# Second-layer features rounded in two parts, their low half kept on VectorE, linear low half in front of the mask product

## What was changed

In the steps whose next step is of the second layer (k = 1 and 2 of each turn), ScalarE now rounds the features in two parts, the first two of the three tiles ahead of the last one, and takes the next linear layer's rounding between the first and the second ReLU instead of behind everything. VectorE does the linear layer's low half ahead of the mask product, then the mask product, the features' low half of two tiles, the addition of the two masked sides, and the features' low half of the third tile, which GpSimd did before. TensorE waits for the low half of the third tile in front of the matmul that reads it. In the first layer the wait for the low half now stands in front of each high x low matmul, in both products. One wait more at the end of network one covers the last loads of `x_res`.

```diff
--- before.py
+++ after.py
@@ -309,6 +309,7 @@
             for s in range(STREAMS):
                 sp.wait_ge(x_loaded[s], 16 * (iters + 1))
                 sp.wait_ge(adj_loaded[s], 16 * (iters + 1))
+                sp.wait_ge(res_loaded[s], 16 * iters)
 
         @block.tensor
         def _(pe):
@@ -870,7 +871,7 @@
         w_hi_ready, w_lo_ready = sem("w_hi_ready"), sem("w_lo_ready")
         half_ready, ones_ready = sem("half_ready"), sem("ones_ready")
         o_ready, oT_psum, hT_ready = sem("o_ready"), sem("oT_psum"), sem("hT_ready")
-        hT_rest_ready = sem("hT_rest_ready")
+        hT_most_ready, hT_most_lo_ready = sem("hT_most_ready"), sem("hT_most_lo_ready")
         hT_hi_ready, hT_lo_ready = sem("hT_hi_ready"), sem("hT_lo_ready")
         adjT_ready, sides_done = sem("adjT_ready"), sem("sides_done")
         wh_psum, wh_hi_ready, wh_lo_ready = sem("wh_psum"), sem("wh_hi_ready"), sem("wh_lo_ready")
@@ -989,11 +990,12 @@
                               hT_hi[s][:, ot], hT_lo[s][:, ot]) for ot in range(KT)]
                     high_pass(pe, ps_wh[:, n % 2, m, :], pairs)
                     low_high_pass(pe, ps_wh[:, n % 2, m, :], pairs)
-                    if m == 0:
-                        pe.wait_ge(hT_lo_ready, after(it, k, 1, 1))
-                        if layer == 1:
-                            pe.wait_ge(hT_rest_ready, after_group(it, group_of(k), 1, 1))
-                    last = high_low_pass(pe, ps_wh[:, n % 2, m, :], pairs)
+                    if layer == 1:
+                        pe.wait_ge(hT_most_lo_ready, after_group(it, group_of(k), 1, 1))
+                    for ot, (a_hi, _, _, b_lo) in enumerate(pairs):
+                        if layer == 0 or ot == KT - 1:
+                            pe.wait_ge(hT_lo_ready, after(it, k, 1, 1))
+                        last = pe.matmul(ps_wh[:, n % 2, m, :], a_hi, b_lo, start=False, stop=(ot == KT - 1))
                 last.then_inc(wh_psum, 1)
 
             def linear(it, k, b):
@@ -1087,13 +1089,18 @@
                 if k % STEPS < STREAMS:
                     act.activation(hT_hi[k % STREAMS], ps_oT_tiles, ACT.Relu).then_inc(hT_hi_ready, 1)
                     return
+                hi, most = hT_hi[k % STREAMS], KT - 1
                 for kt in range(KT):
-                    last = act.activation(hT[:, kt], ps_oT_tiles[:, kt], ACT.Relu,
-                                          bias=col[:, 3 * KT + kt:3 * KT + kt + 1],
-                                          scale=col[:, 2 * KT + kt:2 * KT + kt + 1])
-                last.then_inc(hT_ready, 1)
-                act.wait_ge(hT_ready, after_group(it, group_of(k), 1, 1))
-                act.activation(hT_hi[k % STREAMS], hT[:], ACT.Copy).then_inc(hT_hi_ready, 1)
+                    if kt == 1:
+                        linear_high(it, k - 1, 0)
+                    if kt == most:
+                        act.wait_ge(hT_ready, after_group(it, group_of(k), KT, most))
+                        act.activation(hi[:, 0:most], hT[:, 0:most], ACT.Copy).then_inc(hT_most_ready, 1)
+                    act.activation(hT[:, kt], ps_oT_tiles[:, kt], ACT.Relu,
+                                   bias=col[:, 3 * KT + kt:3 * KT + kt + 1],
+                                   scale=col[:, 2 * KT + kt:2 * KT + kt + 1]).then_inc(hT_ready, 1)
+                act.wait_ge(hT_ready, after_group(it, group_of(k), KT, KT))
+                act.activation(hi[:, most:], hT[:, most:], ACT.Copy).then_inc(hT_hi_ready, 1)
 
             def copy_adjT(it, k):
 
@@ -1138,7 +1145,7 @@
                     if (k + 2) % STEPS < STREAMS:
                         copy_adjT(it, k + 2)
                     relu_hT(it, k + 2)
-                if not last:
+                if not last and (last_two or (k + 2) % STEPS < STREAMS):
                     linear_high(it, k + 1, 0)
 
             act.sem_inc(o_ready, 2)
@@ -1162,13 +1169,6 @@
 
         @block.gpsimd
         def _(pool):
-            def hT_low_rest(it, k):
-
-                pool.wait_ge(hT_ready, after_group(it, group_of(k), 1, 1))
-                pool.wait_ge(hT_hi_ready, after(it, k, 1, 1))
-                pool.tensor_tensor(hT_lo[k % STREAMS][:, KT - 1], hT[:, KT - 1],
-                                   hT_hi[k % STREAMS][:, KT - 1].bitcast(F32), ALU.subtract).then_inc(hT_rest_ready, 1)
-
             def x_power(it, s):
                 pool.wait_ge(x_var_ready, after_group(it, s, 1, 1))
                 pool.tensor_tensor(x_rstd[s % STREAMS][:], x_var[:], minus_half[:], ALU.pow).then_inc(x_rstd_ready, 1)
@@ -1200,8 +1200,6 @@
                 if k in (2, 3):
                     res_scale(it, k)
                     res_shift(it, k)
-                if (k + 2) % STEPS >= STREAMS and not final or k == 1:
-                    hT_low_rest(it, k + 2)
 
             pool.memset(half[:], 0.5).then_inc(half_ready, 1)
             pool.memset(lin_hi[:, :, ONE:ONE + 1].bitcast(F32), 1.0).then_inc(ones_ready, 1)
@@ -1306,13 +1304,20 @@
             def hT_low(it, k):
                 hi, lo = hT_hi[k % STREAMS].bitcast(F32), hT_lo[k % STREAMS]
                 dve.wait_ge(hT_hi_ready, after(it, k, 1, 1))
-                if k % STEPS < STREAMS:
-                    last = dve.scalar_tensor_tensor(out=lo, in0=ps_oT_tiles, scalar=0.0, in1=hi,
-                                                    op0=ALU.max, op1=ALU.subtract)
-                else:
-                    dve.wait_ge(hT_ready, after_group(it, group_of(k), 1, 1))
-                    last = dve.tensor_tensor(lo[:, 0:KT - 1], hT[:, 0:KT - 1], hi[:, 0:KT - 1], ALU.subtract)
-                last.then_inc(hT_lo_ready, 1)
+                dve.scalar_tensor_tensor(out=lo, in0=ps_oT_tiles, scalar=0.0, in1=hi,
+                                         op0=ALU.max, op1=ALU.subtract).then_inc(hT_lo_ready, 1)
+
+            def hT_low_most(it, k):
+                hi, lo = hT_hi[k % STREAMS].bitcast(F32), hT_lo[k % STREAMS]
+                dve.wait_ge(hT_most_ready, after_group(it, group_of(k), 1, 1))
+                dve.tensor_tensor(lo[:, 0:KT - 1], hT[:, 0:KT - 1], hi[:, 0:KT - 1], ALU.subtract
+                                  ).then_inc(hT_most_lo_ready, 1)
+
+            def hT_low_rest(it, k):
+                hi, lo = hT_hi[k % STREAMS].bitcast(F32), hT_lo[k % STREAMS]
+                dve.wait_ge(hT_hi_ready, after(it, k, 1, 1))
+                dve.tensor_tensor(lo[:, KT - 1:], hT[:, KT - 1:], hi[:, KT - 1:], ALU.subtract
+                                  ).then_inc(hT_lo_ready, 1)
 
             def linear_bias(it, k, b):
                 dve.wait_ge(lin_psum, after(it, k, G, b + 1))
@@ -1335,6 +1340,8 @@
             def mask_scores(it, k):
                 dve.wait_ge(u_psum, after(it, k, 1, 1))
                 dve.tensor_tensor(uT2[:], ps_u[:], sides[k % STREAMS][:], ALU.mult).then_inc(uT2_done, 1)
+
+            def add_sides(it, k):
                 dve.wait_ge(uT2_done, after(it, k, 1, 1))
                 dve.tensor_tensor(uT[:], uT2[:, :, 0, :], uT2[:, :, 1, :], ALU.add).then_inc(uT_ready, 1)
 
@@ -1350,12 +1357,18 @@
 
             def step(it, k, final=False):
                 last = final and k == 3
-                if (k + 1) % STEPS < STREAMS and not last:
-                    hT_low(it, k + 1)
-                mask_scores(it, k)
                 if (k + 1) % STEPS >= STREAMS:
-                    hT_low(it, k + 1)
-                linear_low(it, k, 0)
+                    linear_low(it, k, 0)
+                    mask_scores(it, k)
+                    hT_low_most(it, k + 1)
+                    add_sides(it, k)
+                    hT_low_rest(it, k + 1)
+                else:
+                    if not last:
+                        hT_low(it, k + 1)
+                    mask_scores(it, k)
+                    add_sides(it, k)
+                    linear_low(it, k, 0)
                 mask_exp(it, k)
                 linear_bias(it, k, 1)
                 exp_low(it, k)
```

## The program it belongs to

```python
for l in range(L):                                   # network two, L = 2
    m_left  = jnp.einsum('bsh,oh->bso', h, W_left[l])
    m_right = jnp.einsum('bsh,oh->bso', h, W_right[l])
    u_left  = jnp.einsum('bih,bjh->bij', h, m_left) / temper
    u_right = jnp.einsum('bih,bjh->bij', h, m_right) / temper
    u = u_left * adj_tri + u_left * diag_mask + u_right * jnp.swapaxes(adj_tri, 1, 2)
    delta_exp_u = jnp.exp(u) * adj
    attention = delta_exp_u / (jnp.sum(delta_exp_u, axis=2, keepdims=True) + 1e-10)
    h_lin = jnp.einsum('bsh,oh->bso', h, W_lin[l]) + b_lin[l]
    ctx = jnp.matmul(attention, h_lin)
    h = jax.nn.relu(_layer_norm(ctx, ln_a[l], ln_b[l]))
```

## The kernel as it stood

| | |
|---|---|
| time, median of 3 (lowest to highest) | 1786.76 us (1786.39 to 1787.03) |
| the profiled execution: its own time, its span | 1786.28 us, 1784.5 us |
| busy share of the span: PE, DVE, ACT, POOL | 98%, 80%, 58%, 42% |
| granted TensorE clock, mean | 0.995 of full |
| network two | from about 900 us to the end |
| PE from the first factor matmul (L67 n_ps_wh) to the first behind the context products: next factor of layer one, k = 0 | 1120.88 to 1124.09 us |
| the second graph's context products with k = 0: starts of the high and of the next, low-half one | 1123.56, 1123.74 us |
| ScalarE from the end of the addition (L1339) to the start of the masked exponential (L1344), k = 0 | 1120.66 to 1121.15 us |
| the first PE distance again, k = 1, next factor of layer two | 1134.31 to 1137.95 us |
| the same, k = 2, next factor of layer two | 1148.19 to 1151.81 us |
| the same, k = 3, next factor of layer one | 1162.25 to 1165.60 us |

### Its profile

One profiled execution on the slowest core, in us unless ns is written; L12 is line 12 of the kernel. 1 busy time (PEld: TensorE's weight loads), 2 busy tenths in 40 slices (PEclk: granted clock), 3 DMA queues, 4 the chain that ended last, 5 costly groups with the idle time before them and its releaser, 6 DMA issues. The chain is left out here.

```text
span 1784.5 us, 37687 instructions
## 1 busy us (share of the span) xinstructions
PE 1749.5 (98%) x11840; PEld 1717.1 (96%) x11840; DVE 1435.3 (80%) x3907; ACT 1028.8 (58%) x2158; POOL 758.1 (42%) x959
## 2 busy tenths in 40 slices
PE   7999999999999999999899999999999999999996
PEld 7999999999999999999799999999999999999996
DVE  6888888888888888888677877777777778777875
ACT  5565555565555565555555556656565555655564
POOL 4655565655565655566722222222222122211222
PEclk9999999999999999999999999999999999999998
DMA  5110111111111110112111101111011110111110
GB/s 199 52 49 29 59 50 56 47 53 29 59 50 56 42 58 29 59 50 96 64 42 60 59 18 41 59 59 59 18 49 51 59 59 20 56 41 59 59 35 19
DMA packets 73399, 93.96 MB, mean 53 GB/s; under 512 B 4640, under 2 KB 71712, under 8 KB 73376
## 3 DMA queue, kind: packets, MB, share of 16 engines
q1 hardware_dynamic: 73376, 93.68, 16.6%
HBM read 68.49 MB, written 25.17 MB: 52 GB/s over the span
## 5 line engine op out<-in xcount | busy, mean ns | idle before, releaser
L527 POOL TENSOR_TENSOR n_proj_lo<-n_proj,n_proj_hi 128x384 fp32r<-128x384 f32 x256 | 260.9, 1022 | 55.3 <-ACT n_proj_hi L452 55.1
L67 PE MATMUL n_ps_w<-n_w_hi,hT_halves 128*128 128x384 f32 x1152 | 272.2, 344 | 1.2 <-ACT n_ident_r L512 1.2
L72 PE MATMUL n_ps_w<-n_w_hi,hT_halves 128*128 128x384 f32 x1152 | 263.7, 336 | 0.0
L77 PE MATMUL n_ps_w<-n_w_lo,hT_halves 128*128 128x384 f32 x1152 | 263.0, 336 | 0.0
L452 ACT ACTIVATE n_proj_hi<-n_proj 128x384 fp32r<-128x384 f32 x256 | 132.8, 519 | 167.3 <-DVE n_proj L708 166.1
L1178 POOL TENSOR_TENSOR n_c_sigma<-n_c_var,n_half 128x2 f32<-128x2 f32 x64 | 44.6, 697 | 426.8 <-DVE n_c_var L1285 426.8
L72 PEld LDWEIGHTS n_ps_w<-n_w_hi,hT_halves 128*128 128x128 f32 x1152 | 206.7, 189 | 0.0
L77 PEld LDWEIGHTS n_ps_w<-n_w_lo,hT_halves 128*128 128x128 f32 x1152 | 206.6, 188 | 0.0
L708 DVE TENSOR_TENSOR n_proj<-n_ps_w,row 128x384 f32<-128x384 f32 x256 | 142.1, 555 | 69.3 <-PE n_ps_w L77 63.2
L67 PEld LDWEIGHTS n_ps_w<-n_w_hi,hT_halves 128*128 128x128 f32 x1152 | 195.2, 190 | 1.5 <-ACT n_ident_r L512 1.5
L1332 DVE TENSOR_TENSOR n_wh_lo<-n_ps_wh,n_wh_hi 128x512 fp32r<-128x512 f32 x192 | 132.9, 692 | 41.6 <-ACT n_wh_hi L1107 39.6
(11 more groups left out here) (145 smaller groups left out, 4838.5 us busy)
## 6 DMA issues: line engine op xcount, KB each, us to landing
x_in<-x SPq DMA_DIRECT2D x64, 384.0 KB, 4.2
x_res<-x SPq DMA_DIRECT2D x64, 384.0 KB, 3.7
x<-x_out SPq DMA_DIRECT2D x32, 384.0 KB, 2.8
out<-x_out SPq DMA_DIRECT2D x32, 384.0 KB, 2.8
adj_in<-adj SPq DMA_DIRECT2D x64, 128.0 KB, 3.9
n_w_raw<-weights SPq DMA_DIRECT2D x9, 576.0 KB, 6.6
row<-rows SPq DMA_DIRECT2D x12, 192.0 KB, 8.5
w_raw<-weights SPq DMA_DIRECT2D x3, 576.0 KB, 9.0
```

What stands on the lines that cost most here:

```text
L67: pe.matmul(out, a_hi, b_hi, start=(i == 0), stop=False)
L72: pe.matmul(out, a_lo, b_hi, start=False, stop=False)
L77: last = pe.matmul(out, a_hi, b_lo, start=False, stop=(i == len(pairs) - 1))
L527: pool.tensor_tensor(proj_lo[:, b, m], proj[:, b, m], proj_hi[:, b, m].bitcast(F32), ALU.subtract).then_inc(proj_lo_ready, 1)
```

## Forecast, written ahead of the run

The prediction took TensorE to bound the kernel, losing time at waits for VectorE's chain. The chain's last link ending 0.20 us earlier in 32 steps gives 6.4 us: 1780.5 us predicted, range 1774.5 to 1785.

## On the chip

The edit hardly moved the run time (-0.37%).

| | before | after |
|---|---|---|
| time, median of 6 | 1786.51 us | 1779.65 us (1779.50 to 1780.28) |
| the profiled execution: its own time, its span | 1786.28, 1784.5 us | 1779.77, 1778.0 us |
| busy share: PE, DVE, ACT, POOL | 98%, 80%, 58%, 42% | 98%, 81%, 58%, 41% |

The ratio after to before is 0.9963, 95% interval 0.9953 to 0.9973: the kernel is faster by 6.9 us.

The account below looks back on a forecast made before the run.

Parts of the forecast that it names:

- The limit is the wait of the low-half product for VectorE's last low half: TensorE's context products, second graph: low-half product starts 0.34 us behind the high one (undisturbed 0.18), awaiting VectorE's last low half.
- The order: the linear low half leaves the chain (0.47 us), the third tile's low half hides under the exponential: VectorE, mask product to masked exponential: linear low half moves into the wait for scores, the rest's 0.43 us hides.
- the sum: VectorE's instruction times from mask product to masked exponential, 2.33 to 2.13 us; 0.20 us earlier times 32 gives 6.4 us.
- The addition falls from 0.61 to 0.42 us when GpSimd's subtraction is gone: VectorE's addition ahead of the exponential: 0.42 us without GpSimd's subtraction, 0.61 before.
- The 0.08 us by which the features' low half held the factor would be swallowed: TensorE's factor: this 0.08 us delay goes, but the same last wait at the context products swallows the gain.
- ScalarE's extra rounding fits: ScalarE: some 0.2 us extra rounding and 0.5 us linear rounding moved ahead fit before TensorE asks for the high half.
- The rival, waits in front of single factor matmuls costing 15 ns of issue time each: TensorE's factor matmuls, first layer's too: some 1,150 waits cost 17 us, thus about 1797 us; no chance stated.

## Looking back

### Why the prediction was right, and what it did not see

**The main cause, shown.** The kernel gained 6.9 us (1786.51 to 1779.65) because VectorE's chain between the scores and its last low half, the linear layer's for the second graph, became 0.22 us shorter in each of the 32 steps whose next step is of the second layer: 2.33 to 2.11 us from the mask product to the masked exponential. TensorE, busy 98% of the time, stood for the end of that chain at the second graph's context product. 0.22 us times 32 is 7.0 us. Lengthening and shortening the chain moved the time with it: with the linear low half put back behind the features' low halves the chain was 2.35 us and the time 1786.94; with the addition ahead of the features' low half it was 2.00 us and 1775.94. This holds as long as TensorE's last stop is the one at the context products. Two runs had lost that wait and stood at the factor instead, and there the time did not follow the chain: with only the linear half moved the chain was 2.21 us and the time 1786.49, as before the change; with the features' low half in one piece on VectorE as well the chain was 1.94 us, shorter than in any other, and the time 1776.07.

**Step by step.**

- *The limit is the wait of the low-half product for VectorE's last low half.* Held. After the change this product still starts 0.33 us behind the high one (0.34 before), 0.14 us behind the end of the same VectorE instruction. The 0.20 us that TensorE gained in the stretch came from two stops ahead of it, 0.08 us at the factor and 0.10 at the first graph's low-half product. The factor's stop alone would not have paid: it was gone too with the linear low half put back, and the kernel took 1786.94 us.
- *The order: the linear low half leaves the chain (0.47 us), the third tile's low half hides under the exponential.* Held: the sum foresaw 2.13 us and the trace shows 2.11. The third tile's low half starts at 1132.62 with 0.42 us, the exponential's product only at 1133.19.
- *The addition falls from 0.61 to 0.42 us when GpSimd's subtraction is gone.* Held, 0.42 us.
- *The 0.08 us by which the features' low half held the factor would be swallowed.* Held. With 0.10 us of delay put back into the factor by one wait for the whole low half, the context's last wait shrank by 0.11 us and the time stayed at 1779.72 us.
- *ScalarE's extra rounding fits.* Held: the last part of the rounding starts at 1131.54 us and takes 0.42; the factor begins at 1132.44 with no gap.
- *The rival, waits in front of single factor matmuls costing 15 ns of issue time each.* It did not happen, and no run shows the 15 ns. The stretch of TensorE that ends at the context products of k = 0 has 18 such waits now where it had 3, which at that price would be 0.2 us more; it takes 13.80 us in both kernels.

**What it did not see.** The prediction took GpSimd's subtraction for a term of 0.19 us in a sum of terms. That it be gone is a condition of the gain. With the linear low half moved alone, which I expected to bring 8 us, the kernel took 1786.49 us, no gain: GpSimd's subtraction, asked for later, met VectorE's low half of two tiles, which went from 0.68 to 1.23 us, and the wait went over from the context products to the factor (0.71 us between two passes instead of 0.36). With GpSimd relieved and the features in two parts, but the linear low half left where it was, there was no gain either (1786.94 us), since the 0.34 us that VectorE then has to do more take the place of what it saves. With the linear half moved and GpSimd relieved, the features in one piece, it was 1776.07 us. And with the third tile's low half given back to GpSimd in the changed kernel it was 1797.37 us, 17.7 us above the change. So the moved linear half and GpSimd's relief bring the gain together, and neither brought any without the other. GpSimd relieved with the features in one piece and nothing moved was not run.

**What was left.** Two variants stand some 3.6 us under the change: the addition first (1775.94 us) and the features' low half in one piece behind the addition (1776.07 us). In both the addition, which the exponential waits for, no longer stands behind the low half of two tiles. That placement, mask product, low half, addition, costs about 0.11 us a step (shown by the first of the two, where nothing else differs from the change), and the rounding in two parts is not what the gain needs. The two were timed against the kernel before (ratio 0.9944 in both, intervals to 0.9959 and 0.9960), not side by side with the change, whose interval begins at 0.9953; the order of the medians rests on the traces too, where a turn of four steps takes 54.56 and 54.55 us against 54.79.

### What to carry to other kernels

When the busiest engine stands a few tenths of a microsecond at one wait, write down the chain of the engine that ends it, instruction by instruction, and count what can go in front of the event that starts the chain or under another engine's work: here 0.22 us less in each of 32 steps gave 6.9 us, where the sum had said 6.4. Then look for the stop that comes next: with the linear half moved alone the wait left the context products and came back whole at the factor. Before work is moved on VectorE, look at what GpSimd does at the new time: GpSimd's subtraction and a VectorE instruction with both inputs in SBUF ran one behind the other here, so a helper's 0.74 us cost the main chain more (0.54 us a step) than doing the work on VectorE (0.34 us). Within such a chain, the instruction that another engine waits for goes first, if the one put behind it has slack.

### What the runs showed of the hardware

In the steps compared here, VectorE and GpSimd did not run side by side where VectorE's instruction had both inputs in SBUF, as far as the ends of their records tell. The VectorE instruction that started second ended a fixed time behind the end of GpSimd's record, whatever its own start: 0.28 us for 256 elements in the kernel before (this row of POOL ends at 1134.00, the addition at 1134.28) and with the third tile given back to GpSimd (1137.19 and 1137.47), and 0.55 us for 512 elements with the linear half moved alone (1134.51 and 1135.06). Over all such steps of these three traces it is 0.27 to 0.29 us and 0.54 to 0.56 us. Timeline of POOL, kernel before, k = 1:

```profile
1133.26 0.74 POOL L1169 TENSOR_TENSOR hT_halves<-n_hT,hT_halves 128x256 fp32r<-128x256 f32 x1 [5.67 <-ACT hT_halves L1096]
```

GpSimd waits as well: its record is 0.74 us here, where it starts beside the mask product, and longer where VectorE's instruction from SBUF runs first. With only the linear half moved it starts with the addition and takes 1.02 us; with the third tile given back to GpSimd it starts within the features' low half and takes 0.92. Both times it ends 0.60 us behind the end of that instruction (1133.91 and 1134.51, 1136.59 and 1137.19). The mask product, which has one input in PSUM, takes 0.69 us with GpSimd beside it and without.

The Trainium skill, "SBUF — State Buffer", section "SBUF: two separate sides", describes a port pair that the two engines share as an exclusive lock for a whole instruction, held also by a VectorE instruction with two SBUF inputs against a GpSimd one that reads SBUF; whichever starts first blocks the other. The traces agree: 0.68 us became 1.23 beside GpSimd, and 0.42 became 0.96. The Trainium skill, the same page, section "Who interferes with whom", adds that a VectorE instruction with at most one SBUF input, outside the two-port modes, does not contend. The trace agrees: the mask product kept its 0.69 us.
